# Two-layer transformer on eight cores: chunk 0 of the second norm turned by DMA, constant tables built on chip, last scaling on two queues

## What was changed

The small tables `prow`, `onesr` and `iota8` are no longer inputs that are loaded; two iotas on GpSimd, one memset and one subtraction on VectorE make them. The X2 groups are gone, with their eight evictions, and chunk 0 of `x2` is transposed by DMA as the others are. The first query product waits for that, and for the evictions of one half of M; the fifth waits for those of the other half. The last scaling is split at column 384, not 512: ScalarE does the left piece and issues its store from its own queue, and VectorE does the right one with a subtraction and a multiplication. Some searches in the host's Python are cached, which changes no instruction; `SH_W` and `SH_B` are all zero.

```diff
 def r_groups(p):
     keys = []
     keys += [("X1", m) for m in range(8) if p == X1_P[m]]
-    keys += [("X2", m) for m in range(8) if p == X2_P[m]]
...
                 elif kind == "Q":
                     m = key[2]
                     if m == 0:
-                        if n == 0:
-                            r_ring.wait_emptied(t, *[("X2", i) for i in range(8)])
-                            r_ring.wait_emptied(t, *[("M", i) for i in range(16)])
-                        else:
-                            t.wait_ge(x2T_ld, 64 * n)
+                        t.wait_ge(x2T_ld, 64 * (n + 1))
+                    if n == 0 and m % 4 == 0:
+                        r_ring.wait_emptied(t, *[("M", i) for i in range(16) if i // 4 % 2 == m // 4])
...
@@ ScalarE, last tile
+            if f == 15:
+                s.wait_ge(ln4_rs, 16)
+                s.activation(nb4[:, 1:2], nb4[:, 1:2], AF.Copy, scale=rs4[:, 1:2]).then_inc(nb_last, 1)
+                s.wait_ge(nb_last, 1)
-            yt = yb[b][:, 0:512] if f == 15 else yb[b]
+            yt = yb[b][:, 0:384] if f == 15 else yb[b]
             s.activation(yt, yt, AF.Identity, scale=rs4[:, b:b + 1],
                          bias=nb4[:, b:b + 1]).then_inc(y4_out, 1)
+            if f == 15:
+                s.wait_ge(y4_out, 16)
+                s.dma_start(out=y[1920:2048, 0:384], in_=yt).then_inc(y_st[1], 16)
...
@@ VectorE, last tile
+                if f == 15:
+                    v.wait_ge(ln4_mv, 16)
+                    v.tensor_scalar(nb4[:, 1:2], mv4[:, 1, 0:1], -1.0, None, OP.mult).then_inc(ln4_nb, 1)
+                    v.wait_ge(ln4_rs, 16)
+                    v.tensor_scalar(yb[1][:, 384:1024], yb[1][:, 384:1024], mv4[:, 1, 0:1], rs4[:, 1:2],
+                                    OP.subtract, OP.mult).then_inc(y4_half, 1)
+                    return
...
@@ VectorE, start
+            v.memset(onesr_s, 1.0).then_inc(cst_dve, 1)
+            v.wait_ge(io_cst, 5)
+            v.tensor_scalar(prow_s[64:128, :], prow_s[64:128, :], -64.0, None, OP.add).then_inc(cst_dve, 1)
...
@@ GpSimd, start, ahead of the loads of input rows 2 and 3
+            g.iota(iota8_s[:], pattern=[[1, 8]], base=0, channel_multiplier=0,
+                   allow_small_or_imprecise_dtypes=True).then_inc(io_cst, 1)
+            g.iota(prow_s[:], pattern=[[1, 1]], base=0, channel_multiplier=1,
+                   allow_small_or_imprecise_dtypes=True).then_inc(io_cst, 1)
...
@@ SyncE
-            s.wait_ge(ld_row[3], 16)
-            s.dma_start(out=onesr_s, in_=onesr).then_inc(ld_cst, 16)
-            s.dma_start(out=prow_s[:], in_=prow).then_inc(ld_cst, 16)
-            s.dma_start(out=iota8_s[:], in_=iota8).then_inc(ld_cst, 16)
-            s.dma_start(out=gidx_s[:], in_=gidx).then_inc(ld_cst, 16)
             for k in range(NW + 1):
+                if k == 2:
+                    s.dma_start(out=gidx_s[:], in_=gidx).then_inc(ld_cst, 16)
...
-                        if k:
-                            s.dma_start_transpose(out=x2T[k % 2][:, :, 128 * j:128 * (j + 1)],
-                                                  in_=src).then_inc(x2T_ld, 16)
+                        s.dma_start_transpose(out=x2T[k % 2][:, :, 128 * j:128 * (j + 1)],
+                                              in_=src).then_inc(x2T_ld, 16)
                         s.dma_start(out=x2d[r0:r0 + 128, :], in_=src).then_inc(x2_st, 16)
...
-            s.dma_start(out=y[1920:2048, 0:512], in_=yb[1][:, 0:512]).then_inc(y_st[1], 16)
             s.wait_ge(y4_half, 1)
-            s.dma_start(out=y[1920:2048, 512:1024], in_=yb[1][:, 512:1024]).then_inc(y_st[1], 16)
+            s.dma_start(out=y[1920:2048, 384:1024], in_=yb[1][:, 384:1024]).then_inc(y_st[1], 16)
```

More of the change, by code:

```diff
@@ L62 @@
 X2_P = (107, 114, 112, 108, 111, 119, 113, 117)
+SH_W = (0, 0, 0, 0, 0, 0, 0, 0)
+SH_B = (0, 0, 0, 0, 0, 0, 0, 0)
 EV_V = (1, 0, 0, 0, 0, 1, 0, 0, 0, 1, 1, 0, 0, 1, 1, 1, 0, 0, 1, 1, 0, 0, 0, 1)
@@ L70 @@
 LAST = ((6, 0, 512), (7, 512, 896), (0, 896, 1024))
+@functools.lru_cache(maxsize=None)
 def first_step(k):
@@ L123, in wo_at, with at_place, wo_items, bs_items @@
 def wo_at(w, i):
-    return base(w) + WO[i] if w else WO_0[i]
+    return base(w) + WO[i] + SH_W[w] if w else WO_0[i]
 def ln1_at(w):
-    return base(w) + LN1 if w else LN1_0[1]
+    return base(w) + LN1 + SH_W[w] if w else LN1_0[1]
 def mid_at(w):
-    return base(w) + MID if w else MID_0
+    return base(w) + MID + SH_B[w] if w else MID_0
 def bs_at(w, i):
-    return base(w) + BS[i] if w else BS_0[i]
+    return base(w) + BS[i] + SH_B[w] if w else BS_0[i]
 def ln2_at(w, h):
-    return base(w) + LN2[h] if w else LN2_0[h]
+    return base(w) + LN2[h] + SH_B[w] if w else LN2_0[h]
+@functools.lru_cache(maxsize=None)
+def at_place(f):
+    there = {}
+    for i in range(8):
+        for w in range(NW):
+            there.setdefault(f(w, i), []).append((w, i))
+    return there
+def wo_items(p):
+    return at_place(wo_at).get(p, ())
+def bs_items(p):
+    return at_place(bs_at).get(p, ())
 class Ring:
@@ L205, in r_order @@
     for p in range(end):
-        order += r_groups(p) + [("wo", 0, i // 2, i % 2) for i in range(8) if p == wo_at(0, i)]
+        order += r_groups(p) + [("wo", w, i // 2, i % 2) for w, i in wo_items(p) if w == 0]
     return order
@@ L218, in m_order @@
                   AS_0: [("as", 0), ("as", 1)]}.get(p, [])
[L219 to L222, removed]
+        order += [("wo", w, i // 2, i % 2) for w, i in wo_items(p) if w]
         for w in range(NW):
@@ L225, in m_order @@
                 order.append(("mid", w))
-            for i in range(8):
-                if p == bs_at(w, i):
-                    order.append(("bs", w, i // 2, i % 2))
+        order += [("bs", w, i // 2, i % 2) for w, i in bs_items(p)]
     return order
@@ L244, in build_F @@
     b_n = din("b_n", [NEXP * RNK, D])
-    prow = din("prow", [128, 1])
-    onesr = din("onesr", [1, 128])
-    iota8 = din("iota8", [1, 8])
     gidx = din("gidx", [128, 16], I32)
@@ L408, in build_F @@
             sem, ("y4_sb", "bn4", "ln4_mv", "ln4_rs", "ln4_nb", "y4_out"))
-        y4_half = sem("y4_half")
+        y4_half, nb_last = sem("y4_half"), sem("nb_last")
         act_own, gt_dve, gt_exp = map(sem, ("act_own", "gt_dve", "gt_exp"))
@@ L574, in gates @@
                     t.wait_ge(gt_dve, 8)
-                    t.wait_ge(ld_cst, 64)
+                    t.wait_ge(cst_dve, 8)
                     m_ring.wait_free(t, ("bi",))
@@ L632, in group @@
                 new_bank(key)
-                if kind in ("X1", "X2"):
-                    t.wait_ge(*((x1_sb, 4) if kind == "X1" else (x2_sb, 4)))
+                if kind == "X1":
+                    t.wait_ge(x1_sb, 4)
                     for j in range(4):
                         mm = t.matmul(bank[:, 128 * j:128 * (j + 1)],
-                                      (x1[j] if kind == "X1" else x2[0][j])[:, 128 * n:128 * (n + 1)],
+                                      x1[j][:, 128 * n:128 * (n + 1)],
                                       ident[:], start=True, stop=True)
@@ L711, in pe_prog @@
                 gates(p)
[L712 to L715, removed]
+                for w, i in wo_items(p):
+                    wo_half(w, i // 2, i % 2)
                 for w in range(NW):
@@ L718, in pe_prog @@
                         mid_mm(w)
-                    for i in range(8):
-                        if p == bs_at(w, i):
-                            bs_half(w, i // 2, i % 2)
+                for w, i in bs_items(p):
+                    bs_half(w, i // 2, i % 2)
             for q in range(4):
@@ L771, in group @@
                 kind, n = key[0], key[1]
-                if kind in ("X1", "X2") and not XE_V[n + 8 * (kind == "X2")]:
+                if kind == "X1" and not XE_V[n]:
                     r_ring.wait_filled(s, key)
-                    r_ring.empties(s.activation((x1T if kind == "X1" else x2T[0])[:, n, :],
-                                                r_ring.bank(key)[:], AF.Copy), key)
+                    r_ring.empties(s.activation(x1T[:, n, :], r_ring.bank(key)[:], AF.Copy), key)
                 if kind == "M" and not ME_V[n]:
@@ L799, in x2_tile @@
                     s.wait_ge(x2_st, 64 * (w - 1))
-                    if w >= 3:
-                        s.wait_ge(x2T_ld, 64 * (w - 2))
+                    s.wait_ge(x2T_ld, 64 * (w - 1))
                 s.activation(x2[w % 2][j], yb[i], AF.Identity, scale=rs2[:, i:i + 1],
@@ L937, in group @@
                 bank = r_ring.bank(key)
-                if kind in ("X1", "X2") and XE_V[n + 8 * (kind == "X2")]:
+                if kind == "X1" and XE_V[n]:
                     r_ring.wait_filled(v, key)
-                    r_ring.empties(v.tensor_copy((x1T if kind == "X1" else x2T[0])[:, n, :], bank[:]), key)
+                    r_ring.empties(v.tensor_copy(x1T[:, n, :], bank[:]), key)
                 elif kind == "M" and ME_V[n]:
@@ L989, in gates @@
                     settle()
```

(23 more changed lines are left out.)

## The program it belongs to

```
x = layernorm(x + softmax(causal(x Wq (x Wk)^T / sqrt(128))) (x Wv) Wo)          # x: 4 x 4096 x 1024
g = softmax over the top 2 of 8 experts of (row 0 of the sequence) Wr^T
x = layernorm(x + (x + sum_e g_e (x A_e^T) Bw_e^T))
Q, K, V = x W_Q, x W_K, x W_V                                                    # 1024 x 1024 each
x = layernorm(x + reshape(swapaxes(((Q K^T) * 0.99^(t-s), s <= t) V)))
x = layernorm(x + (silu(x Wg^T / 127) * (x Wu^T / 127)) Wd^T / 127)              # hidden 3072, integer weights
```

## Where the time went without the edit

| | |
|---|---|
| time, median of 3 runs | 1083.69 us (1039.46 to 1167.73) |
| profiled execution: its time, its span | 1037.34 us, 1035.8 us |
| spans of the eight cores | 1030.7 to 1035.8 us |
| TensorE busy | 1001.6 us, 97% of the span |
| VectorE, ScalarE, GpSimd busy | 441.8, 406.2, 141.2 us |
| TensorE's share of the chain that ended last | 94% |
| mean granted TensorE clock of the cores | 0.997 to 0.999 |
| TensorE's waits named in the trace before 142 us / after it | 18.6 us / 3.2 us |

### Profiler output for the unedited kernel

The page is one execution under the profiler, slowest core; times in us unless marked ns, Lnnn a source line. Parts: engine busy times, 40 slices in busy tenths (PEclk is TensorE's granted clock), DMA queues, the critical chain, the costliest instruction groups (busy, mean ns, idle before and its releaser), DMA issues.

```text
span 1035.8 us, 16130 instructions; the slowest of 8 cores (1030.7 to 1035.8 us)
## 1 busy us (share of the span) xinstructions
PE 1001.6 (97%) x5261; PEld 488.1 (47%) x5363; DVE 441.8 (43%) x816; ACT 406.2 (39%) x658; POOL 141.2 (14%) x156
## 2 busy tenths in 40 slices
PE   5899999999999999999999999999999999999997
PEld 4565445444554444445454444444444444444443
DVE  2153749474738383844621333243232333222123
ACT  3467654665545564444511222233022313121111
POOL 3122600323213331011120100000000000000000
PEclk9999999999999999999999999999999999999999
DMA  9999543544495535369999684232022301210001
GB/s 165 156 138 197 102 121 84 143 93 132 93 190 126 143 72 152 81 119 197 191 198 172 101 153 112 82 82 62 1 82 61 72 11 46 77 41 1 1 31 72
DMA packets 120612, 107.52 MB, mean 104 GB/s; under 512 B 79699, under 2 KB 96084, under 8 KB 120532
## 3 DMA queue, kind: packets, MB, share of 16 engines
q1 hardware_dynamic: 98884, 68.18, 26.3%
q0 software_dynamic: 21648, 38.29, 23.1%
HBM read 95.46 MB, written 25.17 MB: 116 GB/s over the span
## 4 chain that ended last, share of the span: by engine, by line
PE 94%; DMA 2%; DVE 1%; issue 1%; ACT 1%; POOL 0%; DVEq 0%; ACTq 0%; POOLq 0%
PE pb L742 32%; PE pb L755 16%; PE pb L656 11%; PE pb L663 5%; PE pb L617 5%; PE pb L689 5%; PE pb L670 3%; PE pb L527 3%; PE pb L512 3%; PE pb L644 2%; DMA arena<-xT 2%; PE pb L450 2%; PE pb L684 2%; PE pb L612 1%; PE pb L602 1%
## 5 line engine op out<-in xcount | busy, mean ns | idle before, releaser
L742 PE MATMUL pb<-arena 128*128 128x512 bf16 x1506 | 330.6, 379 | 1.6
L742 PEld LDWEIGHTS pb<-arena 128*128 128x128 bf16 x1536 | 150.3, 98 | 181.0
L755 PE MATMUL pb<-arena 128*128 128x512 bf16 (+2 forms) x776 | 165.6, 372 | 0.8
L1209 DVE SCALAR_TENSOR_TENSOR arena<-pb,arena 128x512 bf16<-128x512 f32 x96 | 65.9, 691 | 223.2 <-PE pb L742 187.3
L906 ACT ACTIVATE arena<-pb 128x512 bf16<-128x512 f32 x96 | 56.4, 597 | 216.2 <-PE pb L742 216.1
L656 PE MATMUL pb<-arena 128*128 128x512 bf16 x501 | 119.2, 379 | 2.6 <-ACT arena L783 1.1
L755 PEld LDWEIGHTS pb<-arena 128*128 128x128 bf16 x792 | 76.6, 98 | 89.6
L1302 POOL TENSOR_TENSOR arena<-arena 128x512 f32<-128x512 f32 (+3 forms) x81 | 89.2, 1101 | 154.2 <-ACT arena L849 151.1
L933 DVE BATCH_NORM_STATS2 st<-arena 128x6 f32<-128x512 f32 x160 | 102.9, 685 | 10.7 <-DVE arena L1036 2.7
L849 ACT ACTIVATE arena<-pb 128x512 bf16<-128x512 f32 (+2 forms) x144 | 78.8, 559 | 31.7 <-PE pb L512 18.2
L656 PEld LDWEIGHTS pb<-arena 128*128 128x128 bf16 x512 | 49.5, 98 | 61.0 <-issue 3.1
(11 more groups left out here) (142 smaller groups left out, 920.2 us busy)
## 6 DMA issues: line engine op xcount, KB each, us to landing
arena<-x SPq DMA_DIRECT2D x7, 2048.0 KB, 8.1
arena<-wgu POOLq DMA_DIRECT2D x23, 512.0 KB, 15.8
x2d<-arena SPq DMA_DIRECT2D x32, 256.0 KB, 2.7
y<-arena SPq DMA_DIRECT2D x15, 512.0 KB, 2.9
arena<-xT POOLq DMA_DIRECT2D x6, 1024.0 KB, 25.9
arena<-wdT POOLq DMA_DIRECT2D x3, 2048.0 KB, 34.9
od<-arena SPq DMA_DIRECT2D x32, 128.0 KB
arena<-od SPq DMA_DIRECT2D x16, 256.0 KB
```

The source lines that it names most:

```text
L742: mm = t.matmul(bank[:], wsb[:, ch, :], x3T[q % 2][:, ch, :], start=(ch == 0), stop=(ch == 7))
L755: mm = t.matmul(pb[b][:, 0:hi - lo], hs[h][:, 128 * j:128 * (j + 1)], wd_blk[h // 8][:, h % 8, lo:hi], start=(h == 0), stop=(h == NH - 1))
L1209: v.scalar_tensor_tensor(hs[h], pb[2 * (h % 4) + 1][:], INV127, hs[h], OP.mult, OP.mult).then_inc(hs_sb, 1)
```

## Expected

The prediction took TensorE to bound the kernel (busy 97% of the span, 94% of the chain). Its terms, -3.0 - 0.5 + 0.4 = -3.1 us, from 1037.34 or 1039.46 us, gave about 1035 us, range 1030 to 1043.

## Timing with the edit

Change in run time: -0.49%.

The kernel after took 1035.09 us in the median of 12 runs, the kernel before, beside it, 1039.59 us. The ratio of the two is 0.9951, 95% interval [0.9938, 0.9964]: 5.1 us less, against 3.1 us forecast. The medians include disturbed runs of up to 1204.72 us, which the ratio leaves out. The profiled execution took 1034.32 us.

A forecast was written before the change was run, and what follows sets the result against it.

The forecast's parts named there:

- the main cause: TensorE, busy 97% of the span: what leaves its queue is worth its full length unless a new wait replaces it.
- The turning: Chunk 0 on TensorE: 32 transposing matmuls (1.8 us) and waits of 0.38 and 0.89 us go, together 3.0 us.
- The half-wise wait: Before the first query product: 0.89 us wait goes, as M's second half is needed only after four products.
- The transposes by DMA: Before the query products: landing after 3.3 us median, 7.8 at worst, leaves room even with a 3 us earlier start.
- The start: Two additional iotas stand ahead of two row loads that TensorE waits for; charged 0.4 us.
- The end: Last scaling and stores: own queue per piece, no bias before VectorE's scaling, one more small ScalarE step; 0.5 us gained.
- The strongest way to the other side: M's groups wait for two banks and a busy VectorE, the start costs more: all 3 us lost and more, about 1040 us.

## Afterwards

### Why the prediction was right, and where its terms were off

**The direction, the range and the main cause hold; that 1035 us came out to a tenth is luck.** The forecast took 3.1 us off a time before of 1037.34 or 1039.46 us and said 1035 us. The kernel before takes 1039.59 us in the median of 12 runs, and by the ratio 0.9951 the change gained 5.1 us (4.5 us when it was run again), not 3.1 us. The main cause is that TensorE, busy 97% of the time, was relieved of the 32 matmuls that turned chunk 0 and of a wait: with the turning by DMA and the half-wise wait alone the kernel gained 3.1 us (0.9970). M is a product of two weight matrices, worked in 16 groups between the steps of the first layer, and the query products read it; the stretch from its first group to the first query product shrank from 55.59 to 53.35 us on every core. Nothing downstream took that back: the following seven chunks kept 347.5 us and the feed-forward part 497.28 us.

**The turning was put at 3.0 us and measured 2.25 us in its stretch.** The forecast added 1.8 us of matmuls at 0.055 us each, a wait of 0.38 us for the last normalised tile and a wait of 0.89 us for the last eviction of M, and took nothing off for what the matmuls had covered. They stood where ScalarE does two scalings of 2.36 us together ahead of an exponential that TensorE needs; with them gone, TensorE waits 0.62 us for that exponential, and 0.23 us for VectorE a little later. 3.0 less 0.85 is 2.2 us. The price of one matmul itself was right: eight took 0.61 us and four 0.39 us, which is 0.055 us each. The Trainium skill's page "TensorE: Matmul & The Clock Gate", in its section "Wait — 56ns, not 53.3ns?", states 55.6 ns from start to start for 128 columns once the array is warm, and by it 32 of them are an estimated 1.78 us. The trace agrees with its 0.055 us.

**The half-wise wait was right.** With one wait for all of M put back into the kernel after, TensorE stood 0.78 us before the first query product again and the stretch was 0.97 us longer, where the forecast had counted 0.89 us.

**The transposes by DMA had room, as forecast.** They landed after 3.2 us in the median and 5.8 us at worst, the last at 127.3 us at the latest, and the query products began at 135.48 us.

**The start was charged 0.4 us for two iotas ahead of the row loads, and no such cost is to be seen.** They start 0.08 us apart and moved the row loads from 3.39 to 3.56 us, but the first of those rows was worked on no later (at 13.51 us before, at 13.31 us after). With the tables alone made on chip the time did not change within the interval (1.0007, 0.9997 to 1.0017). Added to the turning and the scaling they made no timed difference either (0.9957 against 0.9956), though the stretches that are alike on every core were then 1.1 us shorter together, in code that the tables do not touch.

**The end was put at 0.5 us; the edit is worth 0.43 us, and the stretch gained 0.78 us.** With the last scaling alone changed, the time from the last weight load to the end fell from 6.84 to 6.41 us, and from the start of the last aggregate to the last store's issue from 2.72 to 2.32 us. The other 0.35 us is a gap of VectorE in front of the last aggregate, 0.46 us before and 0.10 us after, that also goes when only the turning or only the tables are changed, which don't touch that code. The Trainium skill says in "DMA: Bandwidth & Descriptors", section "Issuing engines are not separate DMA queues", that issuing from several engines saves only the time that a sequencer takes to issue. The trace agrees in size: one issue on SyncE takes 0.34 us, the ScalarE store goes out at 1030.18 us, right behind its own scaling (to 1030.11 us), and the whole edit gained 0.4 us. The second queue, the moved split and the scaling without a bias were changed together, so their shares of the 0.4 us are not shown.

**That the fixed stretches add up to 3.1 us as well is a coincidence.** All stretches that are alike on every core give 3.1 us less, the forecast's sum. But the turning was put 0.75 us too high, a charge of 0.4 us was not there, and 0.35 us came from a gap that no term had.

**What the forecast had no term for is the rest, 1.4 to 2 us by the ratios.** By exclusion it is in the start and in chunk 7, which vary by up to 4.4 and 7.0 us between the cores of one execution: in chunk 7, rows that a gather brings late hold VectorE, the third norm comes late, TensorE stands up to 2.8 us at a time and on some cores then runs at half clock. As the metric is the slowest of eight cores, such stretches count more than their median. Over the executions behind the ratios, the mean span of a core fell by 2.6 us with the turning alone (1034.79 to 1032.22 us), where its fixed stretches give 1.75 us, and with the tables or the scaling alone it moved by +0.1 and -0.4 us, as theirs do. So the turning seems to shorten the varying stretches too. The gathers are the place to look: over the 64 cores of the eight profiled executions, chunk 7 took 41.7 us in the mean where the first of its four gathers was issued at least 2.75 us ahead of the chunk's first query product, and 44.8 us where it was issued less than 1.5 us ahead. In the five executions with the turning that lead was 2.3 us and the chunk took 42.7 us in the mean, in the three without it 1.8 and 43.6 us. But the one execution of the kernel before took 42.3 us, so the cause stays open: no run here isolates it.

**The strongest way to the other side did not come.** It had M's groups wait for their two banks and a busy VectorE, and a start that costs more. M's groups wait for neither in the trace, and the start is not longer (82.44 us to the first group of M, before 83.12 us). VectorE did make TensorE wait, but in front of an output projection, and 0.23 us, not 3.

### What to carry to other kernels

When work leaves the engine that bounds a kernel, look at what its in-order queue did meanwhile: the removed matmuls had covered 0.85 us of waits for other engines, and that much of the 3.0 us came back. A wait that guards a whole buffer can be split by the part that the next instructions read; here that was worth 0.97 us without moving any work. Compare such small changes by stretches at fixed places of the program over all cores, since two stretches that vary by microseconds hide a difference of one in the total time.

### What the runs showed that was not expected

- A stretch that no edit touched changed by a third of a microsecond and more. The last weight load to the end took 6.84 us before, 7.17 us with the turning alone, 6.54 us with the tables alone. Part of it is the gap of VectorE before the last aggregate (0.46 us before, 0.10 us in those two). The rest stands between the last store's issue and the end: 2.6 us, but 3.3 us with the turning alone and 3.4 us with the turning and the scaling. Only in these two a packet of the instruction queue comes after that issue, 0.4 to 1.2 us; that it is the cause was not tested.
- A late gather in chunk 7 cost far more than its wait. On one core of the kernel with only the last scaling changed, TensorE waited 0.80 and 2.27 us with 1.0 us of work between, and behind that the granted clock was 0.50 over 3.4 us, in which eight matmuls took 3.57 us in place of 1.89; the chunk took 47.4 us, and 49.0 us on the worst core, against 41.2 us where nothing waited. Where one wait of 2.27 us stood alone, the granted clock stayed at 1.00 and the chunk took 43.5 us.
- The small loads at the start did little or no harm. Three tables of 0.5 KB and less were loaded or made on chip, and the time was the same within 0.2% (1.0007 [0.9997, 1.0017]). The start may be a few tenths of a microsecond shorter without them; the times cannot tell.
